# Graph attention on one core: one sign instruction for two supersteps, half of it kept in memory, and the table products on VectorE

### What does this kernel compute?

```python
h = jnp.maximum(_layernorm(x, axis=-1), 0.0)
H = h @ W_w.T + W_b
e = (H @ a_src)[:, None] + (H @ a_dst)[None, :] + a_b
e = jnp.where(adj == 0, -jnp.inf, e)
e = jnp.where(e >= 0, e, 0.2 * e)          # leaky ReLU
x = x + jax.nn.softmax(e, axis=1) @ H
```

### Which lines change?

Signs are written into `lo_words`, which holds the four ring slots and eight kept slots (the kept slots are also the home of `xn`). One instruction of 1024 destinations writes the signs of (c, ss) to the ring slot and those of (c, ss + 1) to a kept slot. In the next superstep that chunk is "kept": neither engine makes signs, and the first mask instruction reads the kept slot. Even chunks do this in even supersteps, odd chunks in odd ones; some steps of the first, second and last superstep are made singly. Of the four k, ScalarE makes two and VectorE two in every wide step. In the first superstep ScalarE makes three of four in odd chunks (two before). All table products are made by VectorE, two chunks ahead of use, and GpSimd makes none.

```diff
-    BUILD_SIGNS = (2, 2)
+    WIDE_SIGNS = 2
+    BUILD_SIGNS = (2, 3)
...
+        lo_words = sb("lo_words", [P, RING + C, 512], u32)
+        lo_mask = lo_words[:, 0:RING]
+        xn = lo_words[:, RING:RING + C].bitcast(f32).rearrange("p c (t f) -> p (c t) f", f=F)
...
+        def kept_at(c):
+            return RING + (C // 2) * (1 - c % 2) + c // 2
+        def both(c):
+            return slice(c % RING, kept_at(c) + 1, kept_at(c) - c % RING)
+        def kind(c, ss):
+            if ss == 0:
+                return "two" if c in (4, 6) else "one"
+            if ss == 1 and c in (0, 2) or ss == C - 1 and c % 2:
+                return "one"
+            return "two" if c % 2 == ss % 2 else "kept"
...
+            def signs_of_two(c, ss):
+                for k in range(WIDE_SIGNS):
+                    last = nc.scalar.activation(signs8[:, k, both(c)],
+                                                s_bc[:, bass.ds(ss * 512, 1024)].rearrange("p (s i) -> p s i", s=2),
+                                                ACT.Sign, bias=H[:, K * c + k, T_:T_ + 1])
+                last.then_inc(act_signs, 1)
...
-                    act.wait_ge(steps_used, 8 * m + (r + 1))
-                    act.sem_inc(act_gate, 1)
-                    signs_of(r % 8, r, m + r // 8, (BUILD_SIGNS if build else ACT_SIGNS)[r % 2])
+                    if form != "kept":
+                        act.wait_ge(steps_used, 8 * m + (r + 1))
+                        act.sem_inc(act_gate, 1)
+                        if form == "two":
+                            signs_of_two(c, ss)
+                        else:
+                            signs_of(c, r, ss, (BUILD_SIGNS if build else ACT_SIGNS)[r % 2])
...
+            def signs_of_two(c, ss):
+                for k in range(WIDE_SIGNS, K):
+                    last = V.tensor_scalar(signs8u[:, k, both(c)],
+                                           s_bc[:, bass.ds(ss * 512, 1024)].rearrange("p (s i) -> p s i", s=2),
+                                           nt_col[:, K * c + k:K * c + k + 1], ONE8, ALU.is_lt, ALU.mult)
+                return last
...
-                V.scalar_tensor_tensor(out=lo_mask[:, r % RING], in0=adjT, scalar=EDGE, in1=lo_mask[:, r % RING],
+                V.scalar_tensor_tensor(out=lo_mask[:, r % RING], in0=adjT, scalar=EDGE,
+                                       in1=lo_words[:, kept_at(r % 8) if kept else r % RING],
                                        op0=ALU.bitwise_and, op1=ALU.bitwise_and).then_inc(lo_masks, 1)
...
                     if build:
+                        if c + 2 < C:
+                            dve.wait_ge(D_ready, c)
+                            products(c + 2)
                         tables_lo(c)
...
-                def products(c):
-                    if c >= PRODS:
-                        pool.wait_ge(D_ready, c - PRODS + 1)
-                    for part in range(2):
-                        last = nc.gpsimd.tensor_tensor(
-                            prod[:, c % PRODS, part], H[:, K * c:K * c + K, 0:PAD],
-                            BD_col[:, part, K * c:K * c + K].unsqueeze(2).to_broadcast([P, K, PAD]), ALU.mult)
-                    last.then_inc(prod_by_pool, 1)
```

More of the change, by code:

```diff
@@ L93, in graph_attention_kernel @@
         x_sb = sb("x_sb", [P, TILES, F])
-        xn = sb("xn", [P, TILES, F])
+        lo_words = sb("lo_words", [P, RING + C, 512], u32)
+        lo_mask = lo_words[:, 0:RING]
+        xn = lo_words[:, RING:RING + C].bitcast(f32).rearrange("p c (t f) -> p (c t) f", f=F)
         AT = sb("AT", [P, 2, C, 512], u32)
@@ L98, in graph_attention_kernel @@
         adj8 = sb("adj8", [P, RING, 2048], f8)
-        lo_mask = sb("lo_mask", [P, RING, 512], u32)
         hi_mask = sb("hi_mask", [P, RING, 512], u32)
@@ L117, in graph_attention_kernel @@
         s_col, t_col = H[:, :, S], H[:, :, T_]
-        prod = xn[:].rearrange("p t f -> p (t f)")[:, 0:PRODS * 2 * K * PAD].rearrange(
-            "p (r x k f) -> p r x k f", r=PRODS, x=2, k=K)
+        prod = [home.rearrange("p (x k f) -> p x k f", x=2, k=K) for home in
+                (xn.rearrange("p t f -> p (t f)")[:, 0:2 * K * PAD], ga[:].rearrange("p k f -> p (k f)"),
+                 acc[:].rearrange("p k f -> p (k f)"))]
         small = sb("small", [P, SMALL])
@@ L190, in graph_attention_kernel @@
         prod_ready = sem("prod_ready")
-        prod_by_pool = sem("prod_by_pool")
         tables_hi_ready = sem("tables_hi_ready")
@@ L222, in graph_attention_kernel, with signs_before @@
         g_out_stored = sem("g_out_stored")
+        signs8 = lo_words[:].bitcast(mybir.dt.int8).rearrange("p s (i k) -> p k s i", k=K)
+        signs8u = lo_words[:].bitcast(mybir.dt.uint8).rearrange("p s (i k) -> p k s i", k=K)
+        def kept_at(c):
[8 more added lines that the diff above has]
+            return "two" if c % 2 == ss % 2 else "kept"
+        def signs_before(c, ss):
+            return len([i for s in range(ss + 1) for i in range(C) if (s < ss or i <= c) and kind(i, s) != "kept"])
         def converted(h):
@@ L370, in signs_of @@
             def signs_of(c, r, ss, count):
-                signs = lo_mask[:, r % RING].bitcast(mybir.dt.int8).rearrange("p (i k) -> p k i", k=K)
                 for k in range(count):
-                    last = nc.scalar.activation(signs[:, k], s_bc[:, bass.ds(ss * 512, 512)], ACT.Sign,
+                    last = nc.scalar.activation(signs8[:, k, r % RING], s_bc[:, bass.ds(ss * 512, 512)], ACT.Sign,
                                                 bias=H[:, K * c + k, T_:T_ + 1])
+                last.then_inc(act_signs, 1)
[4 more added lines that the diff above has]
+                                                ACT.Sign, bias=H[:, K * c + k, T_:T_ + 1])
                 last.then_inc(act_signs, 1)
@@ L390, in tables_hi @@
             def tables_hi(c):
[L392 to L395, removed]
+                act.wait_ge(prod_ready, c + 1)
                 act.wait_ge(*converted(RING + c // 2))
                 nc.scalar.activation(BD[:, K * c:K * c + K, :, 0, :],
-                                     prod[:, c % PRODS].rearrange("p x k f -> p k x f"),
+                                     prod[c % PRODS].rearrange("p x k f -> p k x f"),
                                      ACT.Copy).then_inc(tables_hi_ready, 1)
@@ L431, in evict, with step @@
                                              scale=AC_col[:, 0, bass.ds(4 * m + k, 1)]).then_inc(ga_ready, 1)
-                def step(m, r, build=False, turn=True, lag=0):
+                def step(m, odd, r, build=False, turn=True, lag=0):
+                    c, ss = r % 8, m + r // 8
+                    form = kind(c, ss if isinstance(m, int) else 2 + (odd + r // 8) % 2)
                     if turn and r != EVICT:
                         bytes_of(m, r - lag)
-                    act.wait_ge(steps_used, 8 * m + (r + 1))
-                    act.sem_inc(act_gate, 1)
-                    signs_of(r % 8, r, m + r // 8, (BUILD_SIGNS if build else ACT_SIGNS)[r % 2])
+                    if form != "kept":
[5 more added lines that the diff above has]
+                            signs_of(c, r, ss, (BUILD_SIGNS if build else ACT_SIGNS)[r % 2])
                     if build and r < 7:
@@ L455, in _ @@
                 tables_hi(3)
+                act.wait_ge(sbc_ready, 8)
                 for r in range(LEAD, 8):
[L457 to L460, removed]
+                    step(0, 0, r, build=True, lag=1)
+                act.wait_ge(D_ready, C)
+                step(0, 0, 8, lag=1)
+                step(0, 0, 9, lag=1)
                 bytes_of(0, 9)
-                step(0, 10)
-                with act.Fori(1, C - 2) as m:
+                step(0, 0, 10)
+                with act.Fori(0, (C - 4) // 2) as pair:
+                    for odd in (1, 0):
+                        for r in range(LEAD, LEAD + 8):
+                            step(2 * pair + (2 - odd), odd, r)
+                for m in (C - 3, C - 2):
                     for r in range(LEAD, LEAD + 8):
-                        step(m, r)
-                for r in range(LEAD, LEAD + 8):
-                    step(C - 2, r, turn=r < 8)
+                        step(m, m % 2, r, turn=m < C - 2 or r < 8)
                 for r in range(LEAD, 8):
-                    step(C - 1, r, turn=False)
+                    step(C - 1, 1, r, turn=False)
                 for k in range(K):
@@ L641, in signs_of, with masks_of @@
             def signs_of(c, r, ss, ks):
-                signs = lo_mask[:, r % RING].bitcast(mybir.dt.uint8).rearrange("p (i k) -> p k i", k=K)
                 for k in ks:
-                    last = V.tensor_scalar(signs[:, k], s_bc[:, bass.ds(ss * 512, 512)],
+                    last = V.tensor_scalar(signs8u[:, k, r % RING], s_bc[:, bass.ds(ss * 512, 512)],
                                            nt_col[:, K * c + k:K * c + k + 1], ONE8, ALU.is_lt, ALU.mult)
                 return last
```

(40 more changed lines are left out.)

### What did one profiled run look like?

How to read it: one execution, slowest core, us unless ns; L and a number is a source line. 1 busy time by engine, 2 the same in 40 slices (tenths; PEclk the granted TensorE clock), 3 DMA queues, 4 the chain that set the end, 5 groups by cost and what they waited for, 6 DMA issues and landing times. The chain is left out here.

```text
span 306.7 us, 6888 instructions
## 1 busy us (share of the span) xinstructions
PE 265.8 (87%) x2230; PEld 225.0 (73%) x2230; DVE 277.2 (90%) x618; ACT 228.8 (75%) x243; POOL 106.3 (35%) x174
## 2 busy tenths in 40 slices
PE   0699684666898997999999999999999899999993
PEld 0688462555677875788888888877888788888883
DVE  2988689999999979999999999899999998999955
ACT  3098988986839788897989789787978898853311
POOL 0914143777304324133632363244333340110200
PEclk9999978999999999999999999999999999999999
DMA  7999999999985999999999999999999999010101
GB/s 214 237 290 290 289 291 276 222 286 225 235 184 127 267 304 307 291 240 305 311 304 239 316 308 296 259 305 300 288 264 319 304 298 243 1 34 2 32 6 37
DMA packets 23649, 71.64 MB, mean 234 GB/s; under 512 B 4945, under 2 KB 5329, under 8 KB 23633
## 3 DMA queue, kind: packets, MB, share of 16 engines
q1 hardware_dynamic: 12656, 36.78, 44.5%
q0 software_dynamic: 10240, 33.56, 40.3%
q10 hardware_dynamic: 736, 1.11, 1.3%
HBM read 69.34 MB, written 2.10 MB: 233 GB/s over the span
## 5 line engine op out<-in xcount | busy, mean ns | idle before, releaser
L993 PE MATMUL ps<-BD,hi_mask 128*128 128x258 f16 x992 | 224.5, 274 | 21.3 <-DVE hi_mask L656 13.3
L995 PE MATMUL ps<-BD,lo_mask 128*128 128x258 f16 x992 | 224.5, 275 | 0.0
L993 PEld LDWEIGHTS ps<-BD,hi_mask 128*128 128x128 fp8e4 x992 | 97.6, 98 | 41.0 <-issue 27.4
L417 ACT ACTIVATE adj<-raw 128x2048 fp8e4<-128x2048 int32 x56 | 105.7, 1900 | 15.1 <-DMA raw<-in_adj 13.6
L852 POOL DMA_DIRECT2D raw<-in_adj x120 | 68.5, 574 | 136.1 <-ACT adj L417 113.1
L995 PEld LDWEIGHTS ps<-BD,lo_mask 128*128 128x128 fp8e4 x992 | 97.0, 98 | 14.7
L375 ACT ACTIVATE lo_mask<-s_bc,H 128x512 int8 (+1 forms) x100 | 79.9, 856 | 9.9 <-PE ps L995 9.9
L645 DVE TENSOR_SCALAR lo_mask<-s_bc,nt_col 128x512 uint8 (+1 forms) x156 | 75.3, 547 | 0.6 <-issue 0.6
L653 DVE SCALAR_TENSOR_TENSOR lo_mask<-AT,lo_mask 128x512 uint32<-128x512 uint32 x64 | 48.3, 754 | 4.3 <-ACT lo_mask L375 3.4
L512 DVE STREAM_TRANSPOSE AT<-adj 128x256 uint32<-128x256 uint32 x128 | 48.5, 417 | 3.3 <-ACT adj L417 2.4
L656 DVE SCALAR_TENSOR_TENSOR hi_mask<-AT,lo_mask 128x512 uint32<-128x512 uint32 x64 | 49.3, 770 | 2.2
(11 more groups left out here) (102 smaller groups left out, 141.0 us busy)
## 6 DMA issues: line engine op xcount, KB each, us to landing
raw<-in_adj SPq DMA_DIRECT2D x120, 256.0 KB, 8.8
raw<-in_adj POOLq DMA_DIRECT2D x120, 256.0 KB, 9.9
BD<-in_adj SPq DMA_DIRECT2D x8, 256.0 KB, 21.8
BD<-in_adj POOLq DMA_DIRECT2D x8, 256.0 KB, 25.2
out<-res SPq DMA_DIRECT2D x28, 64.0 KB, 8.3
x_sb<-in_x ACTq DMA_DIRECT2D x8, 128.0 KB, 4.7
x_sb<-in_x SPq DMA_DIRECT2D x8, 128.0 KB, 4.8
out<-res SPq DMA_DIRECT2D x6, 32.0 KB, 1.6
```

Source lines behind the costliest of these rows:

```text
L417: nc.scalar.activation(adj8[:, r % RING, :], raw[:, r % RING].rearrange("p s j -> p (s j)"), ACT.Sign, saturate=False).then_inc(raw_conver ...
L993: T.matmul(ps[:, g, 0:2 * PAD], his[:, k, P * g:P * g + P], tables[:, K * c + k, 0], start=first, stop=final)
L995: last = T.matmul(ps[:, 4 + g, 0:2 * PAD], los[:, k, P * g:P * g + P], tables[:, K * c + k, 1], start=first, stop=final)
```

### What were the times without the change?

| what | value |
|---|---|
| median of 3 runs | 306.7 us |
| the profiled execution: its time, its span | 308.33 us, 306.7 us |
| TensorE matmul busy | 265.8 us (87%) |
| VectorE busy | 277.2 us (90%) |
| ScalarE busy | 228.8 us (75%) |
| GpSimd busy | 106.3 us (35%) |
| products on GpSimd (L877), 14 of them | 18.2 us, 1318 ns each |
| TensorE waiting for `hi_mask` (L656), whole kernel | 13.3 us |
| TensorE waiting for `acc` (L716) | 3.2 us |
| VectorE L656, mean over the kernel / mean from 100 to 280 us | 770 ns / 700 ns |
| ScalarE waiting for the `raw` loads ahead of L417 | 13.6 us |

### What was expected?

VectorE was taken to bound the table build, and TensorE, with VectorE close behind, the time from 130 us. Losing 0 to 2 us in the build and winning 3 to 5 us behind it gave 303.5 us, range 297 to 309.

### Did it help?

Slower: a run takes 1.6% more time than it did.

The changed kernel takes 311.99 us (median of 5 runs, 311.69 to 318.11) against 307.44 us (5 runs); the ratio is 1.0164 with a 95% interval of 1.012 to 1.0207. It is slower, where 303.5 us (297 to 309) was forecast. The first profiled execution of the changed kernel was a disturbed one (318.11 us), so the lines here are those of the repeat, whose profiled execution took 310.75 us with a span of 309.1 us.

A forecast was written before the change was run, and what follows sets the result against it.

The forecast's parts named there:

- The contention with GpSimd's products goes: Table build, step 1: masks of 2.68 and 3.09 us return to 0.7; about 4.4 us recovered, some 7 with smaller delays.
- The build ends level or up to 2 us later: First superstep: step 1 some 3 us earlier, but later build steps, about 5.5 us each, no shorter; 0 to 2 us lost.
- Step 1 came early: Table build: step 1 was to be ready some 3 us earlier, despite 9.1 us of products moved to VectorE.
- ScalarE: no relief: Full superstep: eight wide signs at 1.3 us make 10.4 us, against twelve narrow at 857 ns, 10.3 us.
- 3 to 5 us should come back behind the build: Between 80 and 280 us TensorE lacks about 9 us, of which 3 to 5 should be won back.
- VectorE's saving: Full superstep: 8 wide signs replace 20 narrow ones on VectorE, saving 2 to 3 us of 28.
- The danger that the prediction named: ScalarE's wide sign at 1.7 us would give 30.7 us per superstep against TensorE's 28.4, and about 316 us.

### Why was the prediction wrong?

**Main cause.** The changed kernel takes 311.1 to 312.0 us because signs for two supersteps are made in one step. Behind the build (the first superstep, in which the tables are made) that puts 4.6 us of ScalarE's work (a 1.9 us conversion and two signs in 2.73 us) into every second step, where TensorE consumes a step in 3.6 us; ScalarE works in order, VectorE waits for its signs (13.2 us in all, 3.4 before), and TensorE for the masks (9.2 us from 100 to 280 us, 3.9 before). In the build, where VectorE is the limit, VectorE's own signs for two supersteps delay the masks (1.5 us in each of two steps for 0.9). With all signs of 512 destinations in their own steps and the rest of the change kept, the kernel took 304.67 us, 1.2% faster than before. Against that kernel the changed one is 20 matmuls behind by 100 us (2.2 us) and falls 20 more behind from 100 to 280 us. With those narrow signs only moved, so that every second step makes them for two supersteps, the four runs took 311.39 to 320.26 us. With half of one of ScalarE's two signs put off by a superstep it took 306.26 us, although ScalarE then had more to do (242.6 us busy in the whole kernel against 239.2), and TensorE did 1536 matmuls from 100 to 280 us in place of 1504.

**"The contention with GpSimd's products goes": right.** In the kernel before, GpSimd's timeline has

```profile
53.29 2.06 POOL L877 TENSOR_TENSOR xn<-H,BD_col 128x516 f32<-128x516 f32 x2
...
56.42 2.06 POOL L877 TENSOR_TENSOR xn<-H,BD_col 128x516 f32<-128x516 f32 x2
```

just where VectorE's masks took 2.68 and 3.09 us; without those products each takes 0.69 us. The Trainium skill, page "SBUF — State Buffer", section "Who interferes with whom", says that VectorE and GpSimd share a pair of memory ports which one instruction holds for its whole length, and that an instruction of VectorE with two inputs in memory contends with GpSimd's reads. The trace agrees: both masks have two such inputs, they grew by 2.0 and 2.4 us, and each had a pair of products of 2.06 us beside it.

**"The build ends level or up to 2 us later": wrong, to the good side.** Step 1 came early as forecast: its masks were ready at 55.3 us, before at 59.0. The next six steps were forecast at about 5.5 us each, which would have used up that lead; they took 29.8 us together, 5.0 each, before 29.1 us, and without wide signs 28.6 us. The masks of step 7 were ready at 85.1 us (before 88.1), so the build ended 3 us sooner, and 4.5 us sooner with narrow signs alone. The delays beside GpSimd were larger than the 7 us that the forecast set against 9.1 us of products: from 44 to 80 us the instructions of VectorE that lay beside GpSimd's products took some 9.7 us longer than the same ones without them, and the products added some 8.3 us, as each overlaps its neighbours. So against the forecast all of the miss, and more, lies behind the build.

**"ScalarE: no relief", sized as eight wide signs at 1.3 us for twelve narrow ones at 857 ns: mis-sized.** A wide sign took 1436 ns. And instructions in a row overlap: two narrow ones take 1.58 us, two wide ones 2.73 us, so one more costs 0.72 or 1.30 us. In a superstep four single narrow ones and four pairs are then 9.8 us, and four pairs of wide ones 10.9 us: 1.2 us more, not level. The totals agree: from 130 to 250 us ScalarE was busy 26.6 us for every 256 matmuls (one superstep of TensorE), before 25.5. The larger total is not what cost the time: with half a sign put off by a superstep it was larger still, and the kernel faster (306.26 us). The Trainium skill, page "ScalarE: Activation LUTs", section "What ACT_TABLE_LOAD costs", puts an instruction with a pointer bias at 280 ns and 0.833 ns per element, which would be estimates of 706 and 1133 ns here; the trace differs, with 857 and 1436 ns, 1.13 ns for each further element of a sign written one byte in four.

**"3 to 5 us should come back behind the build": the step that failed.** VectorE's saving is as forecast (its signs take 26.2 us from 130 to 250 us, and took 37.4 us from 120 to 240 us before, 2.6 us less per superstep of 28), but it was turned into waiting. TensorE's idle time from 80 to 280 us, read as about 9 us, was 8.2 us and so was there to be won. The sum was made of totals per superstep, and on totals ScalarE fits (26.6 us, where TensorE took 30 us for its 256 matmuls even before). The danger that the prediction named, a wide sign of 1.7 us that would overfill the superstep, was a total as well. ScalarE's total is not what cost the time: with half a sign put off by a superstep its total rose and the kernel got 4.8 us faster. Taking 12 us of ScalarE's work away between 100 and 280 us, by one wide sign in place of two in half of the chunks, left the time at 312.41 us, though there VectorE had 7.7 us more to do. What counts is the step: 4.6 us, then 1.9 us, on an engine that serves the masks in order. In half of the six longest waits ScalarE did not use the slack of the light step to work ahead, as the next conversion first waited 1.5 to 2.4 us for its load; the other three came behind the reading of PSUM at a superstep's end. From 100 to 280 us TensorE did 1504 matmuls against 1534 before, 3.3 us lost where 3 to 5 were to be won. Of these 30 matmuls 10 are missing with narrow signs too, so making two supersteps' signs at once accounts for some 2.2 of the 3.3 us.

**What stays open.** The last 2 us. Both variants that spread ScalarE's signs more evenly over the steps (half a sign later, 306.26 us; ScalarE narrow in every step, 306.64 us) stay behind the one with narrow signs throughout (304.67 us), and both still have two wide steps of VectorE in the build. In the trace of the first of them the gap is there: 343 matmuls from 48 to 100 us against 356 (1.4 us), while from 100 to 280 us it is ahead, 1536 against 1524. So wide signs on VectorE seem harmless behind the build and dear inside it, but a kernel without those two steps was not tried, and the trace of the second, an execution of 309.16 us, shows no such lead (1503). Open is also why the kernel with narrow signs did 10 matmuls fewer than the kernel before from 100 to 280 us, and how the gain of 1.2% divides between the products on VectorE and the third sign that ScalarE took over in odd chunks of the build. The moved narrow signs were no slower than the wide ones in their fastest run (311.39 against 311.1 us); why their other runs took 316 to 320 us is not known.

### What carries over to other kernels?

When one engine feeds another through a ring of a few slots, a sum of work per round isn't enough: work out the largest load of one step on every engine of the chain, in order with what else it does there. Fewer, longer instructions made ahead of need help only if they don't stand in front of something that is needed now. And work can be cheaper on the busiest engine than on an idle neighbour that contends with it: here the products on VectorE, with one sign of ScalarE's more in every second step of the build, were the part that paid.

### What did the runs show of the hardware?

- A mask instruction of VectorE beside GpSimd's products took 2.68 and 3.09 us, and 0.69 us without; VectorE made a pair of products in 1.28 us, GpSimd two in 2.06 us. Moving them onto VectorE, the busiest engine, with a few signs going to ScalarE in exchange, made the kernel 1.2% faster.
- ScalarE's signs written one byte in four cost 1.13 ns for each element beyond the first 512, while its conversion of 2048 elements to adjacent bytes took 1901 ns, 0.93 ns each with its start. On VectorE a sign of twice the length took 853 ns for 547.
- In the changed kernel the granted clock was 0.83 between 70 and 80 us, where TensorE had just idled 2.1 us for a mask, and its matmuls took up to 0.42 us in place of 0.27; with narrow signs it was 1.00 in that stretch. Little time can have been lost by it, as TensorE still waited 0.5 us for the next mask but one, at 81.6 us. The kernel before had idled 1.9 us there and kept 1.00, while the kernel with ScalarE narrow in every step idled 1.9 us at 204 us and had 0.94 from 190 to 220 us, so the rows don't say which idle time costs the clock.
